# A deformable convolution whose tap blocks, shift ranges and bias come from a table row per step of 48 pixels

## The edit

The lowest and highest offsets are kept for each step of 48 pixels: the reductions over the 6 steps of an image are left out, and each step's minima and maxima are transposed by themselves. The arithmetic that makes the table works on 6 times as many elements (432 columns for 72, 2,592 for 432) in 89 chained instructions instead of 79, and gives each step a row of 21 words and a bias row. The number of planes, the corner of the patch and the first shift (`par`) stay those of the pair. In stage C, ScalarE's queue loads a step's words and bias in two DMAs more beside its offsets; the words lie in a ring of 8 rows.

```diff
-PAR_NT, PAR_T0, PAR_NY, PAR_S0, PAR_NX, PAR_TAP = 0, 1, 2, 3, 4, 5
-PAR_T = PAR_TAP + TAPS
-NPAR = PAR_T + NTT
+PAR_NT, PAR_T0, PAR_NY, PAR_S0, PAR_NX = 0, 1, 2, 3, 4
+NPAR = 5
+WORD_T = TAPS
+NWORD = WORD_T + NTT
+WORD_RING = 8
...
+    word_d = nc.dram_tensor("word_d", [BG * NBLK, NWORD], I32).ap()
+    bias_d = nc.dram_tensor("bias_d", [BG * NBLK, 2 * TAPS], FP32).ap()
...
-        ends = room.sb("ends", [P, 2, 2 * G * TAPS, NBLK])
-        end = room.sb("end", [P, 2, 2 * G * TAPS])
-        tapend = room.sb("tapend", [2 * G * TAPS, 2, B])
-        n72 = 2 * G * TAPS
-        f = raw[0:B, 0, 0:16 * n72].rearrange("p (a n) -> p a n", a=16)
-        nr = G * NTT * TAPS
-        reach, reach2 = (raw[0:B, 1, j * nr:(j + 1) * nr].rearrange("p (g t k) -> p g t k", g=G, t=NTT) for j in range(2))
-        fi = room.sb("fi", [B, 2 * G * TAPS], I32)
-        s_lo, s_end = room.sb("s_lo", [B, G, NTT]), room.sb("s_end", [B, G, NTT])
-        par = room.sb("par", [B, G, NPAR])
-        pari = room.sb("pari", [B, G, NPAR], I32)
-        bias = room.sb("bias", [B, G, 2 * TAPS])
+        ends = room.sb("ends", [P, 2, 2, NBLK, 2 * G * TAPS])
+        tapend = room.sb("tapend", [2 * G * TAPS, 2, NBLK, B])
...
             sp.dma_start(par_d.rearrange("(b g) n -> b (g n)", g=G), pari[:].rearrange("b g n -> b (g n)")).then_inc(par_out, 16)
-            sp.dma_start(bias_d.rearrange("(b g) n -> b (g n)", g=G), bias[:].rearrange("b g n -> b (g n)")).then_inc(par_out, 16)
-            sp.wait_ge(par_out, 32)
+            sp.dma_start(word_d.rearrange("(b q) n -> b (q n)", b=B), wordi[:].rearrange("b g q n -> b (g q n)")).then_inc(par_out, 16)
+            sp.dma_start(bias_d.rearrange("(b q) n -> b (q n)", b=B), bias.rearrange("b g q n -> b (g q n)")).then_inc(par_out, 16)
+            sp.wait_ge(par_out, 48)
...
-            def reduce(m, i, h):
+            def reduce(m, j, i, h):
 
                 hold(dve, copied, FREE_BANK + 3 * PAIRS * (m + 1))
                 for which, op in ((0, ALU.min), (1, ALU.max)):
-                    nc.vector.tensor_reduce(ends[:, which, :, 2 * i + h], omst[h][:, 0:2 * G * TAPS], axis=AX.X,
+                    nc.vector.tensor_reduce(ends[:, j, which, 2 * i + h], omst[h][:, 0:2 * G * TAPS], axis=AX.X,
                                             op=op).then_inc(reduced, 1)
-                if i == TH - 1 and h == 1:
-                    dve.wait_ge(reduced, FREE_OM + 2 * (m + 1))
-                    for which, op in ((0, ALU.min), (1, ALU.max)):
-                        nc.vector.tensor_reduce(end[:, which], ends[:, which], axis=AX.X, op=op).then_inc(end_ready, 1)
-
-            def image_ends(b):
-
-                dve.wait_ge(end_t, b + 1)
-                for which, op in ((0, ALU.min), (1, ALU.max)):
-                    nc.vector.tensor_reduce(tapend[:, which, bass.ds(b, 1)], ps[0:2 * G * TAPS, 6, which * P:(which + 1) * P],
-                                            axis=AX.X, op=op).then_inc(tap_ready, 1)
+
+            def image_ends(b, which):
+
+                dve.wait_ge(end_t, 2 * b + which + 1 + FREE_END)
+                turned = ps[0:n72, 6:8].rearrange("p a n -> p (a n)")[:, 0:NBLK * P].rearrange("p (q n) -> p q n", q=NBLK)
+                dst = tapend[:, which, :, bass.ds(b, 1)].rearrange("p q a -> p (q a)")
+                nc.vector.tensor_reduce(dst, turned, axis=AX.X, op=(ALU.min, ALU.max)[which]).then_inc(tap_ready, 1)
...
+            lo, hi, small, mins, o, wid, t_lo, t_end, ty_lo, ty_end, tx_lo, tx_end = (row(j) for j in range(12))
+            first, last, count, width, slow, fast, blocks, tmp8 = (small[:, j * NG:(j + 1) * NG] for j in range(8))
+            by_group = mins[:, 0:NBLK * NG].rearrange("p (n q) -> p q n", n=NBLK)
...
+            for src, dst, op in ((lo, first, ALU.min), (hi, last, ALU.max), (wid, width, ALU.max)):
+                link(V.tensor_reduce(mins[:, 0:NBLK * NG], by_tap(src), axis=AX.X, op=op))
+                link(V.tensor_reduce(dst, by_group, axis=AX.X, op=op))
...
+            link(V.tensor_tensor(by_chunk(t_lo), by_chunk(lo), group(first), ALU.subtract))
+            link(V.tensor_tensor(by_chunk(t_end), by_chunk(hi), group(first), ALU.subtract))
...
+            shape = [B, NQ, NTT, TAPS]
+            over_t = lambda t: by_tap(t[:, 0:NBLK * nk]).unsqueeze(2).to_broadcast(shape)
             ts = counts[:].unsqueeze(1).unsqueeze(3).to_broadcast(shape)
-            link(V.tensor_tensor(reach[:], wide(t_lo[:, nk:n72]), ts, ALU.is_le))
-            link(V.tensor_tensor(reach2[:], wide(t_end[:, nk:n72]), ts, ALU.is_gt))
-            link(V.tensor_tensor(reach[:], reach[:], reach2[:], ALU.mult))
-            link(V.tensor_tensor(reach2[:], reach[:], wide(t_end[:, 0:nk]), ALU.mult))
-            link(V.tensor_reduce(s_end[:], reach2[:], axis=AX.X, op=ALU.max))
-            link(V.tensor_scalar(row(13, nk), t_lo[:, 0:nk], -float(NS), None, ALU.add))
-            link(V.tensor_tensor(reach2[:], reach[:], wide(row(13, nk)), ALU.mult))
-            link(V.tensor_reduce(s_lo[:], reach2[:], axis=AX.X, op=ALU.min))
-            link(V.tensor_scalar(s_lo[:], s_lo[:], float(NS), float(NS - MINS), ALU.add, ALU.min))
-            link(V.tensor_tensor(s_end[:], s_end[:], s_lo[:], ALU.subtract))
-            link(V.tensor_scalar(s_end[:], s_end[:], float(MINS), -float(WIN), ALU.max, ALU.add))
-            by_t = lambda t: t.unsqueeze(2).to_broadcast([B, G, NTT])
+            link(V.tensor_tensor(reach, over_t(ty_lo), ts, ALU.is_le))
+            link(V.tensor_tensor(reach2, over_t(ty_end), ts, ALU.is_gt))
+            link(V.tensor_tensor(reach, reach, reach2, ALU.mult))
+            link(V.tensor_tensor(reach2, reach, over_t(tx_end), ALU.mult))
+            link(V.tensor_reduce(s_end, reach2, axis=AX.X, op=ALU.max))
+            link(V.tensor_scalar(tx_lo[:, 0:NBLK * nk], tx_lo[:, 0:NBLK * nk], -float(NS), None, ALU.add))
...
+            link(V.tensor_tensor(words.rearrange("p g n w -> p n g w")[:, :, :, WORD_T:NWORD], by_t(s_lo), by_t(s_end), ALU.add))
+            link(V.tensor_copy(wordi[:], words))
...
-            def image_ends(b):
-
-                pe.wait_ge(end_ready, 2 * (b + 1))
-                for which in range(2):
-                    last = nc.tensor.transpose(ps[0:2 * G * TAPS, 6, which * P:(which + 1) * P], end[:, which], ident[:])
+            def image_ends(b, j, which):
+
+                if which == 0:
+                    pe.wait_ge(reduced, FREE_OM + 2 * SLOTS * (b + 1))
+                pe.wait_ge(tap_ready, 2 * b + which + FREE_END)
+                pe.sem_inc(spare, 1)
+                for n in range(NBLK):
+                    last = nc.tensor.transpose(ps[0:n72, 6 + n // 4, n % 4 * P:(n % 4 + 1) * P], ends[:, j, which, n], ident[:])
                 last.then_inc(end_t, 1)
...
-NPARSTEP = 79
+NPARSTEP = 89
...
-        bias = room.sb("bias", [P, BG * 2 * TAPS])
+        words = room.sb("words", [1, WORD_RING * NWORD], I32)
+        bias = room.sb("bias", [P, 2, 2 * TAPS])
...
-            eng.reg_load(reg, par[:, bass.ds(at, 1)])
+            eng.reg_load(reg, words[:, bass.ds(at, 1)])
...
+                act.dma_start(words[:, bass.ds((c & (WORD_RING - 1)) * NWORD, NWORD)], word_d[bass.ds(c, 1)]).then_inc(om_in, 16)
+                act.dma_start(bias[:, bass.ds(c & 1, 1)].rearrange("p a n -> p (a n)"),
+                              bias_d[bass.ds(c, 1)].to_broadcast([P, 2 * TAPS])).then_inc(om_in, 16)
...
-                                act.wait_ge(om_in, c * 16 + 16)
+                                act.wait_ge(om_in, c * 48 + 48)
...
-                hold(pool, om_in, c * 16 + 16)
+                hold(pool, om_in, c * 48 + 48)
                 at = om[:, bass.ds(c & 1, 1), 0:2].rearrange("p a q (k x) -> p (a q k) x", k=TAPS)
-                nc.gpsimd.tensor_tensor(at, at, bias[:, bass.ds(now(pool, b_reg, (BG - 1) * 2 * TAPS), 2 * TAPS)].unsqueeze(2)
+                nc.gpsimd.tensor_tensor(at, at, bias[:, bass.ds(c & 1, 1)].rearrange("p a n -> p (a n)").unsqueeze(2)
...
-                        pool.reg_mov(tap_at, bg * NPAR + PAR_TAP)
+                        pool.reg_mov(tap_at, (c & (WORD_RING - 1)) * NWORD)
...
-                        dve.reg_mov(tap_at, bg * NPAR + (PAR_TAP + 1))
+                        dve.reg_mov(tap_at, now(dve, words_at, (WORD_RING - 1) * NWORD) + 1)
...
-                        dve.reg_mov(plane_at, bg * NPAR + PAR_T)
+                        dve.reg_mov(plane_at, now(dve, words_at, (WORD_RING - 1) * NWORD) + WORD_T)
...
+                    dve.reg_mov(words_at, ((bg * NBLK + i * 2 + half + 1) & (WORD_RING - 1)) * NWORD)
...
+                        hold(pe, om_in, c * 48 + 48)
-                            pe.reg_mov(plane_at, bg * NPAR + PAR_T)
+                            pe.reg_mov(plane_at, (c & (WORD_RING - 1)) * NWORD + WORD_T)
```

(117 more changed lines are left out.)

64 lines of the change are left out of this document (37 added, 27 removed).

## What the kernel has to compute

```python
x = x + _L0_conv_ref(_gn(x), ...)   # a Gaussian 7x7 kernel drawn from each image
x = x + _L1_conv_ref(_gn(x), ...)

# _L1_conv_ref
value = (x @ Wv + bv).reshape(B, H, W, G, GC)
dw = depthwise_3x3(inp, Wdw) + bdw
om = dw.transpose(0, 2, 3, 1) @ Wom + bom      # per pixel, group and tap: dx, dy, mask
for k, (ky, kx) in enumerate(3 x 3 taps):
    px = base_x + (kx - K // 2 + off[..., k, 0])
    py = base_y + (ky - K // 2 + off[..., k, 1])
    samp = _bilinear(value, px, py, H, W, b_idx, g_idx)   # 4 corners, zero outside
    out = out + samp * mask[..., k][..., None]
out = out.reshape(B, H, W, C) @ Wo
```

## Baseline

| | before |
|---|---|
| median of 3 executions | 15610.3 us (15602.31 to 15614.21) |
| the profiled execution, its own time | 15624.17 us |
| its span in the profile | 15622.4 us |
| VectorE (DVE) busy | 12898.5 us, 83% |
| TensorE (PE) busy | 11368.5 us, 73% |
| GpSimd (POOL) busy | 8950.8 us, 57% |
| ScalarE (ACT) busy | 6039.5 us, 39% |
| mean granted TensorE clock | 0.872 |

### Its profile

One profiled execution on the slowest core, in us unless ns is written; L12 is line 12 of the kernel. 1 busy time (PEld: TensorE's weight loads), 2 busy tenths in 40 slices (PEclk: granted clock), 3 DMA queues, 4 the chain that ended last, 5 costly groups with the idle time before them and its releaser, 6 DMA issues. The chain is left out here.

```text
span 15622.4 us, 313933 instructions
## 1 busy us (share of the span) xinstructions
PE 11368.5 (73%) x69680; PEld 8702.4 (56%) x69681; DVE 12898.5 (83%) x7182; ACT 6039.5 (39%) x9083; POOL 8950.8 (57%) x3107
## 2 busy tenths in 40 slices
PE   5887657775777777777777777777777777777764
PEld 2444345554665666566556656655666566556653
DVE  5555379997898899899989989898998899899873
ACT  1222123333444444444444444444444444444430
POOL 0000066644677667767766776676666667766740
PEclk9998855556999899999999999999999999999987
DMA  3334366651000011000000010110000000000119
GB/s 106 105 111 126 111 162 179 179 161 61 29 30 32 29 35 38 30 27 27 31 30 29 29 33 32 34 35 29 30 29 29 31 29 29 30 29 29 35 48 260
DMA packets 752350, 963.24 MB, mean 62 GB/s; under 512 B 234473, under 2 KB 678761, under 8 KB 743530
## 3 DMA queue, kind: packets, MB, share of 16 engines
q1 hardware_dynamic: 647786, 796.87, 17.7%
q10 hardware_dynamic: 104448, 165.18, 3.4%
HBM read 544.00 MB, written 417.91 MB: 62 GB/s over the span
## 5 line engine op out<-in xcount | busy, mean ns | idle before, releaser
L1277 POOL TENSOR_TENSOR c_part<-c_hx,c_hy x1536 | 5139.6, 3352 | 2738.5 <-DVE c_vol L1312 2738.5
L1389 PE MATMUL c_acc<-c_ident,c_prod_a 128*128 128x128 f32 x26442 | 3683.7, 295 | 2581.7 <-DVE c_prod_a L1331 2571.1
L1389 PEld LDWEIGHTS c_acc<-c_ident,c_prod_a 128*128 128x128 f32 x26442 | 3167.7, 151 | 3348.6 <-DVE c_prod_a L1331 3335.3
L1331 DVE TENSOR_TENSOR c_prod_a<-c_coef,c_patch 128x1920 f32 (+3 forms) x2052 | 3834.8, 1869 | 552.0 <-PE c_acc L1389 286.1
L1312 DVE TENSOR_TENSOR c_vol<-c_vol,c_part x1536 | 3421.6, 2228 | 642.0 <-issue 455.3
L1088 ACT ACTIVATE c_coef<-c_vol x2052 | 1261.1, 615 | 6051.9 <-DVE c_prod_b L1331 5711.5
L1331 DVE TENSOR_TENSOR c_prod_b<-c_coef,c_patch 128x1920 f32 (+3 forms) x2052 | 3445.9, 1679 | 3.3 <-PE c_acc L1389 3.1
L1389 PE MATMUL c_acc<-c_ident,c_prod_b 128*128 128x128 f32 x23616 | 3205.9, 288 | 152.5 <-DVE c_prod_b L1331 111.9
L1389 PEld LDWEIGHTS c_acc<-c_ident,c_prod_b 128*128 128x128 f32 x23616 | 2811.0, 149 | 397.6 <-DVE c_prod_b L1331 369.3
L1423 PE MATMUL c_acc<-c_zero_x,c_zero_w 128*128 128x384 bf16 x10260 | 2098.6, 337 | 119.8 <-issue 116.4
L1240 POOL TENSOR_TENSOR c_hx<-c_hx,c_om x576 | 1802.7, 3158 | 30.4 <-issue 17.6
(11 more groups left out here) (188 smaller groups left out, 6828.2 us busy)
## 6 DMA issues: line engine op xcount, KB each, us to landing
c_patch<-v_d SPq DMA_DIRECT2D x432, 424.0 KB, 3.9
om_d<-b_omst SPq DMA_DIRECT2D x144, 864.0 KB, 5.6
c_om<-om_d ACTq DMA_DIRECT2D x192, 648.0 KB, 4.1
b_raw<-x_d SPq DMA_DIRECT2D x576, 192.0 KB, 3.9
v_d<-a_zero SPq DMA_DIRECT2D x36, 2448.0 KB, 19.9
v_d<-a_zero SPq DMA_DIRECT2D x32, 1296.0 KB, 20.4
a_xh<-in_x SPq DMA_DIRECT2D x64, 576.0 KB
x_d<-a_tmp SPq DMA_DIRECT2D x64, 576.0 KB, 7.5
```

Of the source, the lines that this page charges most:

```text
L1277: nc.gpsimd.tensor_tensor(dst, *hats_of(src, wy, wx), ALU.mult).then_inc(part_ready, 1)
L1331: nc.vector.tensor_tensor(out[:, 0:n * CCOL].rearrange("p (s x c) -> p s x c", s=n, c=GC), cf.rearrange("p (s x) -> p s x", x=BLK).unsquee ...
L1389: last = nc.tensor.matmul(acc[:, at + j * P:at + (j + 1) * P], prod[:, s * CCOL + j * P:s * CCOL + (j + 1) * P], ident[:], is_transpose=Tr ...
```

## Forecast, written ahead of the run

VectorE was taken to bound stage C, nearly three quarters of the span. From 15,610 us, 865 us (95% of 910, adds 420 plus products 490) came off and 35 us for the table went on: 14,780 us, between 14,620 and 15,000.

## On the chip

New time over old: 0.9826, so faster.

The changed kernel took 15343.8 us (median of 4, 15317.25 to 15348.71), the kernel before 15612.25 us (median of 4, 15602.31 to 15621.37). The ratio is 0.9826, with a 95% interval of 0.9813 to 0.984: 1.7% or 268 us faster, where 830 us had been forecast. 15,344 us lies far outside the range of 14,620 to 15,000 us.

What follows compares the result with a forecast made beforehand.

Steps and rivals of the forecast that it cites:

- VectorE bounds stage C, and the change shrinks it: Stage C: VectorE, busy 10,312 of 11,450 us, is the limit and stays so; its work follows the offsets' ranges.
- Adds, 420 us: Stage C tap adds: blocks shrink from about 41.6 to 36 shifts, 275 ns less for each of 1,536 adds.
- Products, 490 us: Stage C plane products: ranges averaging 8.13 shifts lose 0.6, over 2052 planes at 0.40 us per shift.
- I count 95% of 910 us: Stage C: GpSimd and TensorE waits shrink in proportion, so 865 us of VectorE's saving is seen.
- The loads ride on ScalarE, which has slack: Stage C: a step's two small extra loads go on ScalarE; no cost entered in the sum.
- The table, 35 us: Exposed chain between stages B and C: seven larger instructions add 15 us, 72-wide ones and ten more about 15 to 20.
- Nothing else in stage B: Stage B: the sum held no cost there, only the table's chain between B and C.
- The strongest way to slower: Stage C: clustered offsets shrink nothing, loads delay 192 steps by 0.5 us; with the chain about 15,740 us; slower 0.04.

## Afterwards

### Why the forecast was wrong: the direction held, a third of the size came

The forecast was that smaller tap blocks and plane ranges would save VectorE 910 us of work in stage C, that 95% of it would be seen, and that the table ahead of stage C would cost 35 us more: 830 us in all. In the profiled executions it was 284 us. **The main cause of the outcome: VectorE's instructions in stage C did become 752 us shorter (adds 3422 to 3033 us, products 7284 to 6921 us), but 330 us of that came back as gaps between them (790 to 1,120 us), 185 us of it where a short add no longer covered the time that VectorE's queue needs to make its next product ready; and stage B took 105 us longer, because TensorE stood waiting in it.**

- *VectorE bounds stage C, and the change shrinks it.* Right. VectorE stayed the busiest engine there (90% of the stage before, 87% after; TensorE 75% both times). With the tap blocks alone by step stage C fell by 231 us, and with both by 422 to 432 us.
- *Adds, 420 us.* Measured 389 us, but that is luck: the term was mis-sized by half, and an effect that stood in no term made up for it. The mean add of 2228 ns was read as 41.6 shifts at 1.04 ns per element. The price holds: with all blocks cut to 5 x 5 shifts, an add that meets no GpSimd instruction takes 1.40 us, 25 shifts at that price. But the mean contains adds that GpSimd lengthens, in that kernel to 2.63 us when GpSimd is busy for over nine tenths of the add. GpSimd's own product to a block shows the block's size (2.8, 3.2, 3.8 or 4.5 us), and the undisturbed add that follows agrees (1.40, 1.65, 1.95 or 2.25 us: 25, 30, 36 or 42 shifts). Counted so, the mean block had 30.8 shifts before and 28.0 after, 2.8 less where 5.6 had been forecast. Undisturbed, the adds would have taken 2,599 us before and 2,383 us after, 216 us less; the lengthening fell from 822 to 649 us, which is the other 173 us.
- *GpSimd's part in the adds* stood in no term. With the blocks alone by step the adds fell by 502 us, of which again 216 us are size; with the ranges by step too, 112 us of that were lost, all of it lengthening. Ranges alone by step made the adds 187 us longer (3422 to 3609 us) at unchanged blocks, which took half of the 372 us that the products saved, and the kernel gained 0.1% (ratio 0.9988). In both cases, with the products shorter, the adds overlap GpSimd's work for longer (by 120 and 184 us). The Trainium skill, "SBUF — State Buffer", section "Who interferes with whom", says that a VectorE instruction with two SBUF inputs contends with a GpSimd instruction that reads SBUF, and that one with at most one SBUF input, outside its 2-port modes, does not. The trace agrees: the adds read `vol` and `part`, both in SBUF, and lengthen; the products read `coef` in PSUM, and before the change those of 1,920 elements into `prod_b` took 2.14 us on average where GpSimd was busy for under a tenth of them (50) and where it was for over nine tenths (476).
- *Products, 490 us.* Measured 363 us, at the price forecast (0.39 us per shift for 0.40). The planes lost 0.45 shift on average (16,686 to 15,755 shifts over 2,052 planes), where 0.6 had been forecast: 0.45 for a tap's range and 0.15 for fewer taps in the outer planes. The total is as if the 0.15 had not come; no run separates the two. The term was mis-sized.
- *"I count 95% of 910 us": the step that failed.* It left 45 us for new idle time of VectorE. The idle time grew by 330 us. 185 us of them lie between an add and the product after it, where before the sum was nil; it is 200 us with blocks alone by step, 10 us with ranges alone, and 377 us with blocks of 5 x 5. Between the two, VectorE's queue has to load the product's word and take branches. The trace marks most of these gaps "issue" (66.9 us in 171 gaps before, 165.5 us in 408 after), and in all of the 408 the queue's last instruction ends after the add and 0.05 us before the product starts, in 390 of them without a pause of over 0.25 us since the add's start: it is the queue's work that the product waits for. In some 180 of the 408 the product starts 1.9 us after the add did. An add of 2.2 us hides that, one of 1.4 us does not: before, 580 adds were under 1.9 us, with 47 us of gaps behind them in sum, and after, 893 adds, with 210 us, while longer adds have none at either time (-46 and -24 us, as instructions overlap a little). A smaller part of the gaps over 0.15 us between add and product is put down to ScalarE's copy of the plane to `coef` (8 us before, 55 us after). The other 145 us are spread over a step's first add (63 us), its other adds (65 us) and the products (16 us); no run took them apart further.
- *The loads ride on ScalarE, which has slack.* Right. They cost ScalarE's queue some 360 us in all, and with the same loads put into the kernel before it took 15613.7 us for 15609.7 us. Loaded once for six steps in the changed kernel, they gave back at most 20 us.
- *The table, 35 us.* Right: measured 32.5 us; the instruction at 2,592 elements took 2.85 us for the 2.8 us worked out from its 0.6 us at 432.
- *Nothing else in stage B: the second step that failed.* The sum had no term for stage B, which took 105 us longer. The maxima are transposed into the banks of the minima, so TensorE waits in the middle of a step until VectorE has reduced the minima (111.3 us in 8 waits), and VectorE then waits for TensorE's buffer. The cost was to be read from the diff, in where the two calls stand in the loops. With the two calls moved by one step of the loop, which left the same work in place, the kernel took 15225.2 us, 119 us less than the changed kernel.
- *The strongest way to slower* did not come about: the ranges shrank, and the loads held nothing up.

The shortfall adds up: 158 us less work saved than 910, 330 us of gaps less the 45 us allowed, and 103 us more ahead of stage C, make 546 us, the distance from the forecast's 830 us to the 284 us of the profile.

### What to carry to other kernels

When the busiest engine's instructions get shorter, what lay hidden behind them does not: add up its gaps by the kind of instruction before and after them, and compare the shortest instruction with the distance at which its queue can start the next one. A mean duration of instructions that another engine's work lengthens is not a measure of their size; take the size from instructions that run alone, and ask which ones the neighbour will meet once the rest moves. And when a value is passed through a buffer twice instead of once, find the place of each of its uses in both engines' loops.

### What the runs showed of the hardware that was not expected

- An add of 1,200 elements from two SBUF tiles took 1.40 us with GpSimd idle and 2.63 us on average with GpSimd busy for over nine tenths of it. Some 210 adds that met it for about 0.34 us took 1.60 us. Over the stage this lengthening was 822 of the adds' 3,422 us before the change, and it was not in the forecast at all.
- Two more DMA issues on ScalarE's queue moved the start of its next activation by 1.7 us (0.82 to 2.54 us), 0.84 us of which is the issue of an 84-byte load to one partition, twice the 0.41 us of the 648 KB load beside it.
- VectorE's queue took 1.34 us at the least and 1.57 us in the median from the load of a product's word to the product's start, in the gaps marked "issue" after the change: 0.32 us for the load of one word from SBUF, the rest for the branches, waits and address arithmetic behind it. In some 180 of these 408 gaps the product started 1.9 us after the add, so that adds of 1.4 us left VectorE idle.
